# Four-layer block on one core: order of two transposes in step 3 of the first attention

## What was changed

In step 3 of a unit the two transposes change places. Before, the values are transposed in the early turn, in front of the scores, and the spread reciprocals in the late turn, behind them. After, the spread reciprocals come first and the values behind the scores. VectorE's order follows: `normalise` stands ahead of the maximum of the scores and `v_split` behind it, where it was the other way round. The waits move along: the early turn waits for M to be evacuated and for the spread reciprocals, the late turn for the multiplication by the reciprocals, and step 4 waits for the split of the values.

```diff
--- before.py
+++ after.py
@@ -364,15 +364,15 @@
                     project("kv", b + 1, 0, 4)
                 if st == 2 and this:
                     project("kv", b + 1, 8, 12)
-                if st == 3 and this:
-                    pe.wait_ge(rope_in, NBLOCK * u + 4)
-                    stand(s, pe)
-                    transpose_v()
+                if st == 3 and before:
+                    if this:
+                        pe.wait_ge(rope_in, NBLOCK * u + 4)
+                    else:
+                        pe.wait_ge(o_norm, 2 * u - 1)
+                    pe.wait_ge(spread_done, 2 * u)
+                    transpose_spread()
                 if st == 4 and this:
-                    if before:
-                        pe.wait_ge(o_norm, 2 * u)
-                    else:
-                        pe.wait_ge(v_done, u + 2)
+                    pe.wait_ge(v_done, u + 2)
                     project("q0", b + 1, 0, 6)
                 if st in (5, 6, 7) and before:
                     if st == 5:
@@ -392,13 +392,13 @@
                     project("q1", b, 6, 12)
                 if st == 1 and this:
                     project("kv", b + 1, 4, 8)
-                if st == 3 and before:
-                    if this:
-                        pe.wait_ge(v_done, u + 2)
+                if st == 3 and this:
+                    if before:
+                        pe.wait_ge(o_norm, 2 * u)
                     else:
-                        pe.wait_ge(o_norm, 2 * u - 1)
-                    pe.wait_ge(spread_done, 2 * u)
-                    transpose_spread()
+                        pe.wait_ge(rope_in, NBLOCK * u + 4)
+                    stand(s, pe)
+                    transpose_v()
                 if st == 4 and this:
                     project("q0", b + 1, 6, 12)
                 if st == 6 and before:
@@ -826,8 +826,8 @@
                             dve.wait_ge(t_hi, 2 * (STEPS * u + st - 3) + 1 + i)
                             nc.vector.tensor_tensor(pT[1][:, i, :], s.T[:, i, :], pT[0][:, i, :].bitcast(F32),
                                                     ALU.subtract).then_inc(t_lo, 1)
-                    if st == 3 and this:
-                        v_split(u + 1, (b + 1) % 2)
+                    if st == 3 and before:
+                        normalise(2 * u - 1)
                     if st in (5, 6, 7) and before:
                         t = {5: 0, 6: 1, 7: 3}[st]
                         add_output(u - 1, b - 1, t, s.M[:] if this else s.S[:, t, :])
@@ -843,8 +843,8 @@
                         reciprocals(2 * u - 1)
                     if st == 5 and this:
                         reciprocals(2 * u)
-                    if st == 3 and before:
-                        normalise(2 * u - 1)
+                    if st == 3 and this:
+                        v_split(u + 1, (b + 1) % 2)
                     if st == 6 and before:
                         add_output(u - 1, b - 1, 2, s.M[:] if this else s.S[:, 2, :])
                     if st == 7 and this:
```

## What the kernel has to compute

```python
def _L0_attn_ref(x, W_qkv, W_out, s):
...
    q, k, v = jnp.split(proj, (NQ * HD, (NQ + NKV) * HD), axis=-1)
    q = _apply_rope(q..., cos, sin)
    k = _apply_rope(k..., cos, sin)
    attn = jnp.einsum('bqhmd,bkhd->bhmqk', q, k) * sm_scale
    attn = jnp.where(mask, -jnp.inf, attn)
    w = jax.nn.softmax(jnp.concatenate([attn, sink], axis=-1), axis=-1)[..., :-1]
    out = jnp.einsum('bhmqk,bkhd->bqhmd', w, v).reshape(B, L, NQ * HD)
    return out @ W_out
...
x = _layernorm(x + _L0_attn_ref(x, L0_attn_W_qkv, L0_attn_W_out, L0_attn_s), axis=-1)
```

## Baseline

| | |
|---|---|
| median time (lowest to highest of 3) | 2871.51 us (2869.87 to 2880.82) |
| profiled execution: its own time, its span | 2878.68 us, 2876.5 us |
| busy share of the span: PE, PEld, DVE, ACT, POOL | 89%, 68%, 70%, 54%, 43% |
| from 200 to 1500 us, inside the first attention: PE, DVE, ACT, POOL busy | 1185, 1066, 900, 839 us of 1300 |
| mean granted clock from 200 to 1500 us | 0.98 |

### One profiled run, no edit

One profiled execution on the slowest core, in us unless ns is written; L12 is line 12 of the kernel. 1 busy time (PEld: TensorE's weight loads), 2 busy tenths in 40 slices (PEclk: granted clock), 3 DMA queues, 4 the chain that ended last, 5 costly groups with the idle time before them and its releaser, 6 DMA issues. The chain is left out here.

```text
span 2876.5 us, 42520 instructions
## 1 busy us (share of the span) xinstructions
PE 2546.5 (89%) x12460; PEld 1950.6 (68%) x12460; DVE 2002.8 (70%) x3277; ACT 1559.4 (54%) x3725; POOL 1238.6 (43%) x1100
## 2 busy tenths in 40 slices
PE   4899998999989998999986899995799999799997
PEld 3677666766667666666664676774577777588886
DVE  2788878888788888887884767766476666344543
ACT  2676766767667676676763332322466655342331
POOL 2665766657566565665652300000111111244443
PEclk9999999999999999999997999998799999899999
DMA  3212212122121221212212211113111111110000
GB/s 105 59 49 56 63 49 60 49 56 62 50 60 49 57 60 46 66 49 57 60 45 96 84 42 45 48 44 131 45 38 44 45 37 30 46 43 15 15 0 30
DMA packets 101802, 149.87 MB, mean 52 GB/s; under 512 B 13760, under 2 KB 51136, under 8 KB 100672
## 3 DMA queue, kind: packets, MB, share of 16 engines
q1 hardware_dynamic: 101568, 147.08, 18.6%
HBM read 59.86 MB, written 19.01 MB: 27 GB/s over the span
## 5 line engine op out<-in xcount | busy, mean ns | idle before, releaser
L827 DVE TENSOR_TENSOR b_pT_lo<-T,b_pT_hi 128x512 fp32r<-128x512 f32 x512 | 329.5, 683 | 114.5 <-ACT b_pT_hi L704 112.5
L780 DVE TENSOR_REDUCE b_mx<-S 128x2 f32<-128x1024 f32 x256 | 311.7, 1218 | 89.1 <-PE S L436 89.1
L673 ACT ACTIVATE b_probs<-S,b_nm 128x512 f32<-128x512 f32 x512 | 350.6, 699 | 0.0
L450 PE MATMUL T<-ident,b_probs 128*128 128x128 f32 x2048 | 274.5, 278 | 34.1 <-ACT b_probs L673 18.4
L450 PEld LDWEIGHTS T<-ident,b_probs 128*128 128x128 f32 x2048 | 242.6, 143 | 81.5 <-issue 45.2
L704 ACT CAST b_pT_hi<-T 128x512 fp32r<-128x512 f32 x512 | 274.7, 587 | 39.7 <-PE T L450 33.7
L467 PE MATMUL O<-b_pT_hi,b_v 128*128 128x512 f32 x512 | 224.6, 439 | 27.5 <-DVE b_pT_lo L827 27.3
L502 POOL TENSOR_TENSOR b_rope_x<-b_rope_x,b_cos 128x512 f32<-128x512 f32 (+1 forms) x98 | 161.5, 1648 | 180.3 <-DVE b_rope_s L808 180.1
L467 PE MATMUL O<-b_pT_lo,b_v 128*128 128x512 f32 x512 | 205.5, 401 | 0.0
L436 PE MATMUL S<-b_kl,b_qs 128*128 128x512 f32 x512 | 182.0, 436 | 0.0
L328 PE MATMUL M<-xT_hi,b_wq_hi 128*128 128x512 f32 x392 | 167.7, 428 | 15.0 <-POOL b_wq_lo L553 11.7
(11 more groups left out here) (251 smaller groups left out, 7262.7 us busy)
## 6 DMA issues: line engine op xcount, KB each, us to landing
b_qs<-b_rope_h SPq DMA_DIRECT2D x130, 128.0 KB, 2.3
b_qs<-b_rope_l SPq DMA_DIRECT2D x130, 128.0 KB, 2.3
d_q_raw<-in_w_ternary SPq DMA_DIRECT2D x96, 128.0 KB, 2.0
b_idx<-in_idx SPq DMA_DIRECT2D x33, 260.0 KB, 2.6
b_kh<-b_rope_h SPq DMA_DIRECT2D x66, 128.0 KB, 2.3
b_kl<-b_rope_l SPq DMA_DIRECT2D x66, 128.0 KB, 2.3
w<-b_wsel SPq DMA_DIRECT2D x32, 260.0 KB, 2.1
e_kh<-e_hi SPq DMA_DIRECT2D x64, 128.0 KB, 2.4
```

The source lines that it names most:

```text
L450: last = nc.tensor.transpose(s.T[:, i, P * t:P * (t + 1)], probs[:, head % 2, t, P * kt:P * (kt + 1)], s.ident[:])
L673: last = nc.scalar.activation(probs[:, h % 2, t, :], s.S[:, 2 * ((st - 1) % 2) + i, :], ACT.Exp, bias=nm[:, h % 2, t:t + 1], scale=SCALE, ...
L780: nc.vector.reduce_max(mx[:, st % 2, :], s.S[:, 2 * (st % 2):2 * (st % 2) + 2, :], AX.X).then_inc(mx_done, 1)
L827: nc.vector.tensor_tensor(pT[1][:, i, :], s.T[:, i, :], pT[0][:, i, :].bitcast(F32), ALU.subtract).then_inc(t_lo, 1)
```

## A guess before measuring

TensorE was taken to stand still behind step 3's scores until VectorE's split clears M (45.4 us in 29 units). Gains of 24 x 0.2 + 8 x 0.5 = 9 us, 8 passed on, gave 2863 us, range 2850 to 2876.

## Timing with the edit

Faster: a run takes 0.69% less time than it did.

The changed kernel took 2854.96 us (median of 5; 2846.49 to 2858.89), the kernel before 2873.47 us in the same comparison (median of 5): ratio 0.9931, 95% interval 0.9908 to 0.9953. That is 18.5 us or 0.7% less. The profiled execution of the changed kernel was its fastest, 2846.49 us, and that of the kernel before took 2878.68 us, longer than four of its five other runs, so the two traces lie 32 us apart, more than the medians.

What follows compares the result with a forecast made beforehand.

Steps and rivals of the forecast that it cites:

- the sum: Whole kernel: 24 x 0.2 + 8 x 0.5 = 9 us gained, of which 8 us passed on, to 2863 us.
- The term for the units with sequence 1: Step 3, 8 units: TensorE idles 1.7 us before the scores for most of 2.34 us behind; 0.5 us gained each.
- Ordinary units: Step 3, 24 units: shorter wait and shorter transposes behind the scores gain 0.2 to 0.4 us each, taken as 0.2.
- shorter transposes: Step 3, between wait and products with the values: transposes of the values, 0.46 us for 0.66, at most 0.20 us less.
- The longer transposes in front of the scores: Step 3: up to 0.20 us added, but scores are there before the multiplication ends and the maximum can start.
- The strongest way to the other side: Late spread copy delays scores and all behind by 1.7 us in 8 units: 14 us against 5 gained, 2880 us.

## Review

### Why the prediction was right in direction and range, and wrong in the size of the gain

The prediction was 2863 us (2850 to 2876), 8 us faster, with a chance of 0.66 for a change within 0.5% and 0.22 for a larger gain. The kernel got 18.5 us faster, to 2854.96 us: inside the range, but 0.7%, more than twice the forecast. That the time lies in the range is owed to its width, 13 us to either side, and not to the sum, whose terms were off in both directions. **The main cause is TensorE's clock in the 8 units with sequence 1.** There VectorE was late, TensorE stood still for 2.3 to 3.0 us behind the scores of step 3, before the products with the values, and the granted clock fell from 2.4 to 1.2 GHz (0.62 on average over 4 us behind the pause in one unit); the change cut the pause in two, one part in front of the scores and one behind (1.77 and 0.39 us in one unit, 1.30 and 1.44 us in another), and the clock stayed at 1.00 in seven of the eight units. In the eighth it fell in front of the scores, where it cost some 0.1 us. A unit with sequence 1 fell from 46.38 to 44.56 us on average, 1.82 us, and 8 x 1.82 = 14.5 of the 18.5 us. Five filler matmuls, whose result is overwritten, put into that pause in the old order, with no other change, kept the clock at 1.00 and gave 14.9 us by themselves (ratio 0.9948); the reordering in those 8 units alone gave all of the gain (0.9932); in the other 24 alone, none (0.9998).

Point by point:

- *The term for the units with sequence 1, "I estimate 0.5 us gained in each of 8", is the one that was mis-sized*: it measured 1.82 us. The prediction had the row in its hands, four transposes in 1.11 us for 0.66 "on a slower clock", and priced hardly more than the end of a wait. Here the slow clock did not end with the first rows behind the pause: in one unit of the kernel before, matmuls of 0.62 us and more went on for 5 us.
- *Ordinary units (sequences 0, 2 and 3), 0.2 us each*, out of 0.19 us because the multiplication is shorter than the split, and up to 0.20 us because shorter transposes follow the wait: they gained 0.10 to 0.13 us. The maximum does start 0.19 us earlier, but the next maximum only 0.11 us, since it waits for TensorE's scores of step 4. TensorE resumes 0.11 us earlier behind the bank M: it starts 0.14 us after the multiplication's end, where it started 0.06 us after the split's. The shorter transposes, 0.43 us for 0.66, gave next to nothing: the products with the values start 0.39 us after the transposes, where it was 0.41 us. 24 x 0.12 = 2.9 us.
- *The longer transposes in front of the scores cost nothing*: right in the ordinary unit read here. TensorE was through with the scores before VectorE took up the multiplication (869.18 and 869.57 us).
- *The strongest way to the other side*, that the late copy of the reciprocals would delay scores and maximum by 1.7 us in 8 units: the wait came as foreseen, 11.0 us in 7 units, but the stretch from the maximum of step 2 to that of step 3 took 6.49 us for 6.58. The maximum waits for VectorE's earlier work, and the delayed scores still came before VectorE was free (1004.26 and 1004.43 us in one unit), but for 0.19 us in the unit with the slow clock.
- *The sum*, then: 14.5 + 2.9 = 17.4 us, by the traces, of the 18.5 us between the medians. Of the two terms only the first shows in the measured times: with the other 24 units reordered alone the 2.9 us did not appear.

Upstream of the clock stands a meeting of two engines. In units with sequence 1 GpSimd subtracts the output weights (2.35 us) while VectorE runs a predicated copy. The copy takes 1.88 to 2.54 us there, before and after the change, and 0.72 to 0.94 us in step 2 of the other units; that makes VectorE late and the pause long. The copy ends 0.60 us behind the subtraction or, where it takes 2.46 us and more, 0.60 us behind the spread copy of the reciprocals, which GpSimd runs next, as if it had waited for the one or the other. The Trainium skill, page "GPSIMD Engine Reference", section "1. Specifications", says that GpSimd shares its interfaces to SBUF with VectorE and contends with VectorE's instructions that read two SBUF operands. The traces agree that the two hold each other up; which of them waits was not always the same: with the spread copy moved ahead of the subtraction, the predicated copy took 2.93 us in five units, and 0.73 us in three, where the subtraction took 3.35 to 3.44 us for 2.84. The pause followed the copy: 3.42 us in the five, 1.2 us in the three.

What stays open: the turn of the loop, from the last unit of a group to the first of the next. All engines stand still there, TensorE for 2.4 to 2.9 us, and the clock fell behind that in 4 of 6 turns of the trace before and in none of 6 after; with the filler matmuls in one, with only the units of sequence 1 reordered in two, with only the others reordered in all six. In the traces before and after this makes 1.06 us a turn, 6.4 of the 32 us between them (14.5 and 2.9 us lie in the units, 3.9 us before the first maximum of the attention, 4.4 us behind its last), but the pause itself is no shorter, and one profile a kernel does not tell how often it happens in the others' executions. So why the reordering in 8 units gave 18.5 us, and not the 14.5 us of these units, is not shown. How much of the gain is owed to the cut of the pause and how much to its being shorter (1.77 + 0.39 us for 2.34, 0.18 us less in one unit) was not separated either.

### What to carry to other kernels

A pause of TensorE can have two prices, its length and the slow clock behind it (here 1.8 us behind a pause of 2.3 to 3.0 us); where a trace shows longer matmuls behind a pause, price the whole stretch until they are short again, not the wait. Filler matmuls in a pause, into a bank that is about to be overwritten, are a cheap way to measure that price, and here they earned four fifths of the gain. When a reordering helps, try it on the part of the units that looks different: here a quarter of them held all of it.

### What the runs showed of the hardware

Behind the scores of step 3 the clock fell after pauses of 2.33 to 2.95 us in all 16 cases (the 8 units with sequence 1 in the kernel before, and in the one where only the other units were reordered), and after 3.42 us in all 5 (the kernel with the spread copy moved ahead of the subtraction). After pauses of 1.4 to 1.7 us in units with sequence 3 it fell in 1 of 8 of the changed kernel, in 3 of 8 of the one with the earlier spread copy, and in none of 8 of each of the other four. After pauses of 1.29 to 1.85 us in front of the scores, in the changed kernel and the one with only sequence 1 reordered, it fell in 2 of 16 (1.30 and 1.78 us). It never fell after the pauses of 1.13 to 1.24 us of the units with sequence 0 and 2. At the turn of the loop it fell after 2.4 to 3.1 us in 15 of 36 cases. One such stop, of the same turn before and after the change, once with slow matmuls behind it and once not ("issue" means that TensorE waited for nothing that the profile shows):

```profile
777.50 1.67 PE L450 MATMUL T<-ident,b_probs 128*128 128x128 f32 x8 [2.46 <-issue]
...
778.83 0.78 PE L328 MATMUL M<-xT_hi,b_wq_hi 128*128 128x512 f32 x1
779.40 0.63 PE L328 MATMUL M<-xT_lo,b_wq_hi 128*128 128x512 f32 x1
```

```profile
763.65 1.09 PE L450 MATMUL T<-ident,b_probs 128*128 128x128 f32 x8 [2.45 <-issue]
764.49 0.47 PE L328 MATMUL M<-xT_hi,b_wq_hi 128*128 128x512 f32 x1
764.81 0.39 PE L328 MATMUL M<-xT_lo,b_wq_hi 128*128 128x512 f32 x1
```

So the length of a pause alone did not tell whether the clock fell behind it: 2.45 us did not bring the slow clock, and 1.30 us did. The Trainium skill, page "TensorE: Matmul & The Clock Gate", section "HAM oscillation — how this bites in real kernels", describes a kernel in which each wait between bursts of matmuls brings the slow clock back, so that the price is paid once per burst. The trace of the kernel before agrees for step 3 of the units with sequence 1, where it was paid in each of 8, 1.8 us on average (1.3 to 2.9 us); at the turn of the loop it was paid in 4 of 6.
